# A recommendation tower: the first pair of tiles looks up seven tables and gathers two, tables split through PSUM, side copy on ScalarE

### Which function is being tuned?

```python
e = stack([tbl_f[ids[:, f]] for f in range(26)], axis=1)      # 2048 x 26 x 128
sd = einsum('bfd,bd->bf', e, dense)
ss = einsum('bfd,bgd->bfg', e, e)
z = concatenate([dense, sd, ss[:, iu, ju]], axis=1)           # iu, ju: triu, k=1
h = concatenate([z, dense], axis=1)                           # 2048 x 607
h = maximum(h @ W_top1 + b_top1, 0)                           # 512
h = maximum(h @ W_top2 + b_top2, 0)                           # 256
y = h @ W_top3                                                # 1
```

### Which lines change?

Two of the nine tables (7 and 8, called EXTRA, of 1,250 rows) are gathered for the first pair, with two more gathers and transposes per tile; from the second pair on they are looked up. Table 0 is looked up for the first pair in plain float32 from its raw load, without a split, and is split later. Each table has its own raw buffer, in which its low part is written in place, and its own buffer of ids; all are issued from one queue with no waits between. The high part is copied twice by ScalarE, once into PSUM (eight chunks of the table), and VectorE subtracts that PSUM copy. `place` moves from VectorE to ScalarE. The pre-added weight `w1d` lands in `gram`, and SyncE's loop is unrolled.

```diff
+EXTRA = [7, 8]
+FIRST = [("look", 0), ("look", 1), ("turn", 0), ("look", 2), ("turn", 1), ("look", 3), ("turn", 2), ("look", 4),
+         ("turn", 3), ("look", 5), ("turn", 4), ("look", 6), ("extra", 0)]
+WHOLE = [0]
+SPLIT_ORDER = [k for k in range(NP) if k not in WHOLE + EXTRA] + WHOLE + EXTRA
...
+            for k in range(NP - len(EXTRA)):
+                load_picks(0, k)
+                load_table(k)
...
+            def split_table(n):                                  # ScalarE
+                k = SPLIT_ORDER[n]
+                if n > 0:
+                    act.wait_ge(low_ready, n)
+                act.wait_ge(raw_loaded[k], 32)
+                nc.scalar.copy(split.bitcast(F32R), raw[k][:, 0:SPLIT_CH, :]).then_inc(high_ready, 1)
+                nc.scalar.copy(high[k][:, :, :], raw[k][:, :, :]).then_inc(high_ready, 1)
...
+            def place(pair, fresh):                              # ScalarE, was VectorE
+                act.wait_ge(look_moved, NP * pair + NP)
...
+                nc.scalar.copy(emb[1][:, :, NR:NR + n],
+                               side[:, 0:n, :].rearrange("d s b -> d b s")).then_inc(placed, 1)
...
+            split_table(5)
+            move_turn(0, 0, 3, True)
+            move_look(0, 5, True)
+            move_turn(0, 0, 4, True)
+            move_look(0, 6, True)
+            split_table(6)
+            move_extra(0)
+            place(0, True)
+            split_table(7)
...
+            def split_table(n):                                  # VectorE
+                k = SPLIT_ORDER[n]
+                dve.wait_ge(high_ready, 2 * (n + 1))
+                if k in WHOLE:
+                    dve.wait_ge(looked_up, k + 1)
+                if CHS[k] > SPLIT_CH:
+                    nc.vector.tensor_tensor(low[k][:, SPLIT_CH:CHS[k], :], raw[k][:, SPLIT_CH:CHS[k], :],
+                                            high[k][:, SPLIT_CH:CHS[k], :].bitcast(F32), ALU.subtract)
+                nc.vector.tensor_tensor(low[k][:, 0:SPLIT_CH, :], raw[k][:, 0:SPLIT_CH, :], split,
+                                        ALU.subtract).then_inc(low_ready, 1)
...
+            mark(0, 0, True)
+            mark(0, 1, True)
+            split_table(0)
+            mark(0, 2, True)
...
+            mark(0, 6, True)
+            split_table(5)
+            split_table(6)
+            mark(1, 0, False)
+            mark(1, 1, False)
+            mark(1, 2, False)
+            split_table(7)
+            mark(1, 3, False)
+            split_table(8)
+            mark(1, 4, False)
+            dve.wait_ge(w1d_loaded, 16)
+            nc.vector.tensor_tensor(w1x[:, :], w1d[:, 0, :], w1d[:, 1, :], ALU.add).then_inc(w1x_ready, 1)
+            dve.wait_ge(w1x_ready, 1)
+            turn_gram(0, 0)
+            for k in range(5, NP):
+                mark(1, k, False)
+            turn_gram(0, 1)
...
+                if is_pair(pair, 0) and k in WHOLE:              # TensorE, look
+                    pe.wait_ge(raw_loaded[k], 32)
+                    parts = [(raw[k][:, c, :], hot[k % HOTS][:, c, :].bitcast(F32)) for c in range(CHS[k])]
```

More of the change, by code:

```diff
@@ L83 @@
 LAST_STAGES = [[("turn", 0)], [("turn", 1), ("turn", 2)], [("turn", 3)], [("turn", 4)]]
[L85 to L90, removed]
+EXTRA = [7, 8]
+FIRST = [("look", 0), ("look", 1), ("turn", 0), ("look", 2), ("turn", 1), ("look", 3), ("turn", 2), ("look", 4),
+         ("turn", 3), ("look", 5), ("turn", 4), ("look", 6), ("extra", 0)]
+assert [k for kind, k in FIRST if kind == "look"] + EXTRA == list(range(NP))
+WHOLE = [0]
+SPLIT_ORDER = [k for k in range(NP) if k not in WHOLE + EXTRA] + WHOLE + EXTRA
+SPLIT_CH = 8
 EVEN = KR // 16 * 16
@@ L93 @@
 BANK = {x: n % TBANKS for n, x in enumerate(PASSAGE)}
+FIRST_BANK = {x: n % TBANKS for n, x in enumerate(FIRST)}
+EXTRA_BANK = len(PASSAGE) % TBANKS
 GRAM_BANKS = 2
@@ L135, in build @@
         xT = [sb(f"xT{q}", [D, P]) for q in range(2)]
-        raw = [sb(f"raw{j}", [P, max(CHS), D]) for j in range(RAWS)]
         high = [sb(f"high{k}", [KR, CHS[k], D], F32R) for k in range(NP)]
+        with ExitStack() as loading:
+            raw = [loading.enter_context(nc.sbuf_tensor(f"raw{k}", [KR, CHS[k], D], F32)) for k in range(NP)]
         low = [sb(f"low{k}", [KR, CHS[k], D], F32R) for k in range(NP)]
         row_i = {ch: sb(f"row_i{ch}", [KR, ch], I32) for ch in sorted(set(CHS))}
-        ids_here = [sb(f"ids_here{r}", [P, 2 * P], I32) for r in range(HOTS)]
+        ids_here = [sb(f"ids_here{k}", [P, 2 * P], I32) for k in range(NP)]
         hot = [sb(f"hot{r}", [KR, max(CHS), 2 * P], F32R) for r in range(HOTS)]
         side = sb("side", [D, NP, P])
+        extra = sb("extra", [P, 2, len(EXTRA), D])
         gram = sb("gram", [P, SLOT, WIDE])
@@ L157, in build @@
         psR = ctx.enter_context(nc.psum_tensor("psR", [P, 512], F32))
-        psH1 = ctx.enter_context(nc.psum_tensor("psH1", [P, M1, P], F32))
-        psF = ctx.enter_context(nc.psum_tensor("psF", [P, 4, P], F32))
+        psM = ctx.enter_context(nc.psum_tensor("psM", [P, 2, 4, P], F32))
+        psH1 = psM[:, 0, :, :]
+        psF = psM[:, 1, :, :]
         psH2 = psF
+        split = psM[0:KR, :, :, :].rearrange("p h m j -> p (h m) j")
         psY = psF[0:1, KT, :]
         row_at = {ch: sum(c for c in row_i if c < ch) for ch in row_i}
-        w1d = raw[NP % RAWS][:, 0:2 * H1 // D, :].rearrange("d (s c) j -> d s (c j)", s=2)
+        w1d = gram[:, :, :].rearrange("p i j -> p (i j)")[:, 0:2 * H1].rearrange("d (s c) -> d s c", s=2)
         h1_whole = [psH1[:, m, :] for m in range(M1)]
@@ L180, in build @@
         rest_ids_loaded = sem("rest_ids_loaded")
-        picks_loaded = [sem(f"picks_loaded{r}") for r in range(HOTS)]
+        picks_loaded = [sem(f"picks_loaded{k}") for k in range(NP)]
         dense_loaded = [sem(f"dense_loaded{q}") for q in range(2)]
         gathered = [[sem(f"gathered{q}_{g}") for g in range(NG)] for q in range(2)]
-        raw_loaded = [sem(f"raw_loaded{j}") for j in range(RAWS)]
+        raw_loaded = [sem(f"raw_loaded{k}") for k in range(NP)]
+        extra_gathered = [sem(f"extra_gathered{q}") for q in range(2)]
+        extra_turned = sem("extra_turned")
+        extra_moved = sem("extra_moved")
         high_ready = sem("high_ready")
@@ L216, in moved @@
             q, kind, g = x
+            if kind == "extra":
+                return look_moved, NP
             if kind == "look":
@@ L224, in previous @@
             if is_pair(pair, 0):
-                history = [((1, "look", g), -1) if kind == "look" else ((0, "turn", g), 0)
-                           for kind, g in FIRST]
+                history = [((1, "look", g), -1, FIRST_BANK[kind, g]) if kind == "look" else
+                           ((0, kind, g), 0, FIRST_BANK[kind, g]) for kind, g in FIRST]
                 if looks:
-                    history += [(y, 0) for y in PASSAGE if y[0] == 1]
+                    history += [(y, 0, BANK[y]) for y in PASSAGE if y[0] == 1]
             else:
[L230 to L235, removed]
+                history = [(y, pair - 1, BANK[y]) for y in PASSAGE]
+                history += [(y, pair, BANK[y]) for y in PASSAGE if looks or y[1] == "turn"]
+            at = max(n for n, (y, _, _) in enumerate(history) if y == x)
+            for y, which, bank in reversed(history[:at]):
+                if bank == history[at][2]:
                     return moved(which, y)
@@ L250, in load_dense, with load_picks @@
                 sp.dma_start(rows[q][:, 0, :], dense[bass.ds((2 * pair + q) * P, P), :]).then_inc(dense_loaded[q], 16)
-            def load_picks(pair, k, fresh):
-                if not fresh:
-                    sp.wait_ge(hot_ready, NP * pair + (k + 1 - HOTS))
+            def load_picks(pair, k):
+                if not is_pair(pair, 0):
+                    sp.wait_ge(hot_ready, NP * pair + (k + 1 - NP))
                 here = picks[bass.ds(NP * pair + k, 1), :].broadcast_to([P, 2 * P])
-                sp.dma_start(ids_here[k % HOTS][:, :], here).then_inc(picks_loaded[k % HOTS], 16)
+                sp.dma_start(ids_here[k][:, :], here).then_inc(picks_loaded[k], 16)
             def load_table(k):
-                if k >= RAWS:
-                    sp.wait_ge(low_ready, k + 1 - RAWS)
                 rows_of = tables[PICKED[k]].rearrange("(p c) d -> p c d", c=CHS[k])
                 for lo, hi in ((0, EVEN), (EVEN, KR)):
-                    sp.dma_start(raw[k % RAWS][lo:hi, 0:CHS[k], :], rows_of[lo:hi]).then_inc(raw_loaded[k % RAWS], 16)
+                    sp.dma_start(raw[k][lo:hi, :, :], rows_of[lo:hi]).then_inc(raw_loaded[k], 16)
             sp.dma_start(idx[:, 0, :], ids[:, 0, :]).then_inc(first_ids_loaded, 16)
[L268 to L275, removed]
+            for k in range(NP - len(EXTRA)):
+                load_picks(0, k)
+                load_table(k)
+                if k == 1:
+                    load_dense(0, 0, True)
+                if k == 3:
```

(175 more changed lines are left out.)

### Where does the old version spend its time?

How to read it: one execution, slowest core, us unless ns; L and a number is a source line. 1 busy time by engine, 2 the same in 40 slices (tenths; PEclk the granted TensorE clock), 3 DMA queues, 4 the chain that set the end, 5 groups by cost and what they waited for, 6 DMA issues and landing times.

```text
span 384.9 us, 15086 instructions
## 1 busy us (share of the span) xinstructions
PE 348.7 (91%) x6512; PEld 327.2 (85%) x6512; DVE 248.6 (65%) x141; ACT 128.5 (33%) x378; POOL 270.4 (70%) x280
## 2 busy tenths in 40 slices
PE   0866599997999999999999999999999999999977
PEld 0766599986999899988999889989999889998975
DVE  4999599366791688619892588809893489804330
ACT  2454132151331524223332424224332324324422
POOL 6887777777777777777777777777777777776000
PEclk9999989999899999999999999999999999999999
DMA  7999644324332243422343243422343233221000
GB/s 172 258 251 251 185 106 107 82 57 99 77 92 82 56 98 91 98 55 68 89 102 83 55 95 82 99 65 62 89 99 91 56 91 81 72 54 51 4 3 1
DMA packets 23958, 35.69 MB, mean 93 GB/s; under 512 B 6674, under 2 KB 18082, under 8 KB 23932
## 3 DMA queue, kind: packets, MB, share of 16 engines
q0 software_dynamic: 8704, 17.84, 19.1%
q1 hardware_dynamic: 15196, 17.47, 18.4%
q10 hardware_dynamic: 32, 0.01, 0.0%
HBM read 35.29 MB, written 0.01 MB: 92 GB/s over the span
## 4 chain that ended last, share of the span: by engine, by line
PE 79%; DVE 7%; DMA 6%; issue 6%; SPq 1%; ACT 1%; DVEq 0%
PE psT L547 32%; PE psG L586 13%; PE psH L618 12%; PE psT L558 8%; PE psF L631 7%; DVE hot L469 4%; PE psH L609 3%; DMA raw<-tbl 3%; DMA ids_here<-picks 3%; PE psF L639 2%; DVE low L511 1%; PE psF L599 1%; DVE gram L491 1%; ACT high L430 1%; PE psT L618 0%
## 5 line engine op out<-in xcount | busy, mean ns | idle before, releaser
L326 POOL DMA_INDIRECT rows<-tbl,idx x272 | 269.5, 991 | 83.7 <-issue 81.7
L469 DVE TENSOR_TENSOR hot<-ids_here,psR 125x2048 fp32r<-125x2048 int32 (+1 forms) x72 | 174.6, 2463 | 14.5 <-PE psT L547 9.9
L547 PE MATMUL psT<-hot,high 125*128 125x256 f32 x624 | 93.3, 294 | 19.7 <-DVE low L511 17.1
L491 DVE STREAM_TRANSPOSE gram<-psG 128x864 f32<-128x864 f32 (+1 forms) x32 | 43.1, 1431 | 105.1 <-PE psG L586 105.1
L547 PEld LDWEIGHTS psT<-hot,high 125*128 125x128 f32 x624 | 81.2, 194 | 23.6 <-issue 16.4
L547 PE MATMUL psT<-hot,low 125*128 125x256 f32 x624 | 87.6, 284 | 0.0
L547 PEld LDWEIGHTS psT<-hot,low 125*128 125x128 f32 x624 | 81.0, 191 | 0.0
L353 ACT COPY emb<-psT 128x128 f32<-128x128 f32 x72 | 29.5, 410 | 129.2 <-PE psT L547 129.2
L586 PE MATMUL psG<-emb 128*27 128x27 f32 x4096 | 54.0, 194 | 11.3 <-issue 7.0
L586 PEld LDWEIGHTS psG<-emb 128*27 128x27 f32 x4096 | 44.9, 104 | 20.9 <-issue 15.8
L363 ACT COPY emb<-psT 128x512 f32<-128x512 f32 (+1 forms) x80 | 43.5, 556 | 18.4 <-PE psT L558 18.4
(11 more groups left out here) (30 smaller groups left out, 100.0 us busy)
## 6 DMA issues: line engine op xcount, KB each, us to landing
ids_here<-picks SPq DMA_DIRECT2D x72, 128.0 KB
rows<-tbl,idx POOLq DMA_INDIRECT x272
raw<-tbl SPq DMA_DIRECT2D x6, 448.0 KB
raw<-tbl SPq DMA_DIRECT2D x3, 560.0 KB
rows<-dense SPq DMA_DIRECT2D x16, 64.0 KB
w1p<-w_pairs SPq DMA_DIRECT2D x1, 702.0 KB
raw<-w_dense SPq DMA_DIRECT2D x1, 512.0 KB, 7.7
w2s<-w SPq DMA_DIRECT2D x1, 512.0 KB
```

The source lines that it names most:

```text
L326: pool.indirect_dma_start(out=rows[q][:, s, :], out_offset=None, in_=tables[f], in_offset=bass.IndirectOffsetOnAxis(ap=idx[:, tile, f:f + ...
L469: nc.vector.tensor_tensor(hot[k % HOTS][:, 0:ch, :], ids_here[k % HOTS][0:KR, :].unsqueeze(1).broadcast_to([KR, ch, 2 * P]), psR[0:KR, row ...
L491: nc.vector.transpose(dst, src).then_inc(gram_turned, 1)
L547: last = nc.tensor.matmul(psT[BANK[1, "look", k]][:, 0:2, :], part[:, c, :], hot[k % HOTS][:, c, :], start=(m == 0), stop=(m == len(parts) ...
```

### How long did it take before?

| | |
|---|---|
| time, median of 3 (lowest to highest) | 387.97 us (383.62 to 388.74) |
| the profiled execution: time, span | 386.7 us, 384.9 us |
| TensorE busy | 348.7 us (91%) |
| VectorE busy | 248.6 us (65%) |
| ScalarE busy | 128.5 us (33%) |
| GpSimd busy | 270.4 us (70%), 272 gathers of 991 ns on average (median 944 ns near the end), 269.5 us |
| TensorE busy in 0:10, 10:20, 20:30, 30:40, 40:50 us | 0.12, 7.98, 7.32, 5.94, 6.98 us |
| TensorE busy in 100:140 us | 39.30 us |
| TensorE's wait for the low parts, in total | 17.1 us, 6 times |

### What did the forecast say?

VectorE's one-hots were taken to pace TensorE until pair 1's last look-up, TensorE itself after that. VectorE's terms, 10.5 - 0.7 - 2 - 1 - 5.4, gave a gain of about 1.5 us: 386.0 us predicted, range 380 to 390.5.

### Faster or slower?

Slower: a run takes 0.67% more time than it did.

| | before | after |
|---|---|---|
| median of 20 runs | 386.69 us | 388.5 us |
| ratio, 95% interval | | 1.0067 (1.0036 to 1.0098) |
| the profiled execution: time, span | 386.7 us, 384.9 us | 386.54 us, 384.7 us |
| TensorE starts the first products | 43.31 us | 38.38 us |
| gap inside the first products | 2.27 us | 5.36 us |

A forecast was written before the change was run, and what follows sets the result against it.

The forecast's parts named there:

- in the first pair TensorE only follows: First pair of tiles: TensorE follows VectorE; pair 1's one-hots pace it until the last look-up, which starts at 69.85 us.
- two one-hots and the side copy off: VectorE ahead of the last one-hot: 2 x 2.83 us, a 1.48 us copy and its 3.34 us wait removed, 10.5 us.
- the waits for ScalarE on: VectorE, first pair: about 2 us at the first split, some 0.2 us for each of five tables, 5.4 us after table 6.
- the sum: VectorE's work before the last one-hot of pair 1: 10.5 - 0.7 - 2 - 1 - 5.4, a gain of about 1.5 us.
- the change is worth what it moves the last one-hot, and nothing more: After the last look-up of pair 1 TensorE is busy 39 of every 40 us, so only moving that one-hot counts.
- VectorE's idle time before the split of table 0: After table 6: look-up 2.62 us, ScalarE's move of the result 0.7 us, both copies of table 0 2.1 us; 5.4 us.
- The wait for the first split: Split of table 1 needs two ScalarE copies after its load, so VectorE waits about 2 us where it had worked.
- the strongest way to slower: Table splits: the PSUM handshake costs a full 1.3 us per table, and the time becomes 391 us.
- Four more gathers: GpSimd: 5 us more, but most of 12.8 us of stretching goes, so gathers end earlier; TensorE does not wait for that.

### Why was the prediction wrong, and where it was right?

**The main cause of the loss.** The change brings the first products of TensorE forward, from 43.3 to 38.4 us, into the time in which the weights and the last tables still fill the DMA engines. There TensorE stops for 5.4 us, waiting for nothing that the profile shows, against 2.3 us before. VectorE's new order has a one-hot right behind, which must wait until TensorE has finished the first look-up of pair 1 (4.4 us of waiting); the first gram and more one-hots come after it. The look-up ran 0.9 us longer than before, at a granted clock of 0.50, and ended at 51.4 us (51.8 us before), so the lead of 4.9 us was gone. The last look-up of pair 1 then starts at 73.6 us instead of 69.9 us. Of these 3.7 us, 2.2 us come back where the loop begins, because a stop of 2.6 us among the products there shrinks to 0.4 us; the 1.5 us that are left are near the 1.8 us by which the medians differ. Both links of the loss are shown by runs. With the weight loads alone held back until that look-up, the gap was 1.1 us, the last look-up started at 68.4 us, and the kernel took 383.1 us (0.9917 of the kernel before) where the change took 388.5 us (1.0067). With the loads left as they are and only the first gram moved ahead of that one-hot, the gap stayed at 5.1 us, the last look-up started at 69.9 us, and the kernel took 384.4 us (0.9935). And in the kernel before, whose VectorE turns the gram at that point, 1 MB of extra loads lengthened the gap to 4.2 us and the time stayed (1.0004).

**The step that failed: that in the first pair TensorE only follows, so that VectorE, once past its splits, runs on to the last one-hot by itself.** The forecast took the last look-up 1.5 us forward and named 386.0 us, half a per cent under the 387.97 us that three runs of the kernel before had given (20 runs gave 386.69 us). It added up VectorE's work (two one-hots and the side copy off, the waits for ScalarE on). TensorE's gap of 2.3 us was in the trace before, but it lay beside VectorE's work and cost nothing, so no term of the sum held it. Two things made it count: it grew with the loads, and the new order has VectorE wait for the look-up behind it. Without those loads the sum came out: 69.85 - 1.5 = 68.35 us was forecast for the last look-up, and 68.42 us was measured with the weights held back. That it fits to 0.1 us is partly luck: the sum had no term for a wait of 1.27 us before the last split, nor for 1.91 us of small waits of VectorE that the kernel before had (0.58, 0.72 and 0.61 us).

A second step failed as well: that the change is worth what it moves the last one-hot, and nothing more. With the first gram moved ahead the last look-up stood where it had been before, and the kernel was still 2.0 us faster than the kernel before, 1.3 us of it by the look-up where the loop begins; with the weights held back it was 3.9 us faster, not 1.5 us. The gain where the loop begins had no term. The range, 380 to 390.5 us, held the time; the direction was wrong.

**The waits of the first pair: right.** VectorE's idle time before the split of table 0 was forecast at 5.4 us and measured 5.37 us: it waits for the look-up of table 6, the move of its result and two ScalarE copies. The wait for the first split was forecast at about 2 us and measured 1.83 us. The three later waits of VectorE for ScalarE's copies were 0.41, 0.59 and 0.24 us, and a wait of 1.39 us before the last split was in no term; the strongest way to slower that the forecast named, 1.3 us for each table through the PSUM handshake, did not happen.

**GpSimd: right.** Four more gathers were forecast to cost nothing, because gathers would stop stretching (12.8 us over the kernel by the forecast; 269.5 - 272 x 0.944 is 12.7). The gathers of the 17 tables took 257.2 us instead of 269.5. The longest fell from 2.05 to 1.13 us and the last started 7.4 us earlier. With the side copy back on VectorE for pairs 1 to 7, gathers stretched to 2.07 us again, and the time did not move (1.0063 against 1.0067). The Trainium skill, "SBUF — State Buffer", section "Who interferes with whom", says that VectorE copies in a two-port mode lock GpSimd out; the stretched gathers beside the copy, and the plain 0.94 us ones without it, fit that, but no trace shows in which mode the copy ran. In the kernel before, gathers beside a large subtraction with both inputs in SBUF stretched as well, to 1.33 to 1.78 us; beside the change's subtractions, with one input in PSUM, they kept to 0.94 or 0.95 us in the first 50 us.

**What stays open.** That the gap is an instruction page is inferred: TensorE always stopped after the same product and went on 2.4 to 2.7 us after a 16 KB packet of the instruction queue had started, and that packet started late only when other loads filled the DMA engines. No run moved the page itself. Why the stop where the loop begins is shorter was not tested; there too a packet of that queue starts 2.3 to 2.4 us before TensorE goes on, before and after. How much the lower clock alone costs was not tested. Whether the two remedies, the weights held back and the gram moved ahead, add up was not tried. The change's profiled execution, 386.5 us, is below the median of 388.5 us: from the look-up at the loop's start to the end it took 288.0 us, the one before 289.7 us, and those of the four experiments 289.0 to 291.9 us. What makes this spread the traces do not show.

### What carries over to other kernels?

When work is pulled forward, look at what else runs at its new time: here a burst of loads lengthened a stop in the middle of TensorE's own products, most likely by holding up its instructions, and such a gap is booked as "issue", with no releaser. A gap that costs nothing now is beside some other engine's work; before reordering that engine, ask what its next instruction will wait for. Loads that are needed late (here the weights, used at about 76 us) are best issued late, once the startup traffic has drained: held back until the first look-up of pair 1, they made the change 0.8% faster than the kernel before instead of 0.7% slower.

### What was not expected of the hardware?

- A gap of TensorE inside 256 back-to-back small products followed the DMA load: with the change's order 1.13 us with the weights held back and 5.08 to 5.50 us in the three profiles with all its loads, and in the kernel before 2.27 us, or 4.20 us with 1 MB more. The 1.13 and 2.27 us do not differ by the load: the instruction packet starts 1.7 to 1.8 us after the first product in both, but the one stops after 208 products and the other after 169.
- The look-up of one table in plain float32 (table 0, TensorE's first work, at 7.78 us) took 5.62 us for 8 chunks, in 16 matmul records; the next, split table's high and low parts took 1.19 + 1.13 us. The fairer comparison is the kernel before, whose first look-up, also TensorE's first work, took 2.04 + 1.65 us from split parts. The longer look-up cost almost nothing: the next table's low part was ready only at 12.05 + 1.22 = 13.27 us, and its look-up began at 13.42 us.
- The side copy of 128 x 1152 took 2.3 us on ScalarE and 1.45 us on VectorE. For pairs 1 to 7 the choice of engine did not move the measured time.
